# A GNN kernel on one NeuronCore: a new order of the instructions in its index stage

## The chip, the cores and the metric

The kernel runs on one NeuronCore of one Trainium2 chip. The metric is the device time of one execution in microseconds (us); the figure quoted is the median of the runs of one version. Nothing but the order in which instructions stand in three of the engines' queues is changed, so the question is one of waiting, not of work.

## The reference, cut to what matters

`x` is [512, 128], `adj` a sparse 0/1 matrix [512, 512], the edge table has one row of 128 numbers for each pair (i, j).

```
# layer 1: gated recurrent update of the nodes
agg[i]  = sum over j of adj[i,j] * x[j] * T[i,j]          # T = edge_table as [512, 512, 128]
gi = agg @ w_ih.T + b_ih ;  gh = x @ w_hh.T + b_hh
r = sigmoid(gi_r + gh_r) ; z = sigmoid(gi_z + gh_z) ; n = tanh(gi_n + r * gh_n)
x = layernorm(x + (1 - z) * n + z * x)
# layer 2: attention with 4 heads over the same neighbours
h = x @ W ; energy = leaky_relu(s_src[i] + s_dst[j]), masked by adj ; softmax ; h' = attention @ h
x = layernorm(x + h')
```

## The kernel before, in words

Nodes are laid out as four tiles t = 0 to 3 of 128 rows (one row to a partition). The kernel does not read the whole edge table. It lists the edges of each tile in up to 320 slots, builds one-hot matrices that map slots to rows (`rowhot`) and to columns (`colhot`), computes from them the row numbers in the edge table, and gathers those rows with ten indirect DMAs of 128 rows, one for each chunk of slots. Chunks 0 to 7 are two to a tile; chunks 8 and 9 hold the slots left over from tiles 0, 1 and 2, 3. `ORDER` (line 22) is the order in which the chunks are made, `IDX` (line 23) groups them for the seven index steps.

All of this is the **index stage**. Every engine has one queue, in an order written out by hand, and executes it in that order; semaphores tie the queues together. The steps that the text below names, with the helper's lines:

- TensorE: `base(t)` (L536, L537) sums the degrees of the rows ahead of each row of tile t. `turn(t)` (L545) transposes tile t of `adj` by four products with the identity. `ranks(t)` (L555) takes prefix sums along the turned tile. `select(k)` (L577) multiplies the positions by the row one-hots, four matmuls (eight narrower ones for k = 4 and 9); it waits for `colhot` of k-2, since two PSUM banks take turns. `index(e)` (L587 to L593) multiplies one-hots by index columns. `source_rows(c)` (L611) gathers rows of `x` for a chunk with 12 matmuls, `target_rows(k)` (L620) the one-hots of two, and `source_features(k)` is both for a group of chunks. `hidden(k, ...)` (L632) is a float32 product of `x` with gate k of the recurrent weights.
- VectorE: `keep_base(t)` (L990), `held_slots(t)` (L995), `row_onehot(t)` (L1000), `col_onehot(k)` (L1011, compares the result of `select(k)` with the slot numbers), `edge_index(e)` (L1019, hands the row numbers to GpSimd) and `split_x` (L1026, L1029, splits `x` in bfloat16 parts for `source_rows`).
- ScalarE: `bits(t)` (L374) and `keep_degree(t)` (L380) count the edges, `keep_turned(t)` (L385) copies what `turn(t)` left, `positions(t)` (L391) turns the output of `ranks(t)` into `posm`, `sums(t)` (L395) sums `adj` a second way, `keep_xr(k)` (L400) copies the gathered rows. Between these stand copies of the transposes of `x` (L410), of `w_hh` (L416) and of `w_ih` (L426), and `hn_sb` (L421).
- GpSimd: the ten gathers (L347), each after its `edge_index`.

At the end of the stage TensorE adds up the counts (L733), VectorE makes a flag of them (L1073 to L1077), and every engine reads the flag and branches (here always to the sparse case). The first work behind the branch are VectorE's products (L1162) of gathered edge rows and rows of `x`, and TensorE's `aggregate(0)` (L758), which follows `hidden(1)` (L742) in its queue. From there to the end the program is not touched.

## Time and profile before

| | |
|---|---|
| median of 3 runs | 65.69 us (65.69 to 66.09) |
| the profiled execution | 66.07 us, of which the span from first to last instruction is 64.3 us |
| mean granted TensorE clock | 0.977 of full |
| busy over the span | PE 44.2 us (69%), VectorE 40.6 (63%), ScalarE 27.4 (43%), GpSimd 13.1 (20%) |
| index stage on TensorE | from the first products at 5.7 us to `aggregate(0)` at 29.9 us |

Times inside the profile are us from the start of the span. In the timeline rows a line gives start, the time from the start of the first instruction to the end of the last, engine, source line, operation, what is written and read, shape, and how many instructions are merged; in square brackets stands how long the engine sat idle before it and what ended that idle time. TensorE's instructions overlap, so its steps are measured from the start of one to the start of the next.

### The profile page before, as it was taken

Reading aid. Unit: us, or ns where it says so; the run is one execution under the profiler, and the core shown is the slowest. Engines: PE = TensorE matmul, PEld = TensorE weight load, DVE = VectorE, ACT = ScalarE, POOL = GpSimd, SP = SyncE. Lnnn points to the kernel's source line nnn. Section 1 sums busy time; section 2 is a strip of 40 time slices with the busy share of each in tenths; the row PEclk is TensorE's granted clock in tenths of the full one; section 3 lists DMA queues with packets and bytes.
Section 4 is the critical chain, followed back from the end, with each engine's and each line's share of the span. In section 5 each row is a group of like instructions: output and inputs, shape, how many; then the busy total and the mean of one; then the engine's idle time right before and its main releaser. Section 6 shows DMA issues by size and latency. Waiting matters only on the chain.

```text
span 64.3 us, 1552 instructions
## 1 busy us (share of the span) xinstructions
PE 44.2 (69%) x569; PEld 38.5 (60%) x569; DVE 40.6 (63%) x155; ACT 27.4 (43%) x63; POOL 13.1 (20%) x26
## 2 busy tenths in 40 slices
PE   0002599993959497499999897994998989960000
PEld 0002469792848476496999674894986979950000
DVE  4877987956646460066005797697578937999640
ACT  0805447746029609472227662668184028000100
POOL 1920004828816557400000005000000000000000
PEclk9999999999999999999999999999999999999955
DMA  0676980110330111300000000000000141000023
GB/s 0 170 156 198 384 195 0 41 46 0 76 56 0 41 41 41 66 15 10 0 0 0 0 0 10 5 0 0 0 0 10 38 91 35 10 0 10 0 80 88
DMA packets 4617, 3.08 MB, mean 48 GB/s; under 512 B 2016, under 2 KB 3808, under 8 KB 4608
## 3 DMA queue, kind: packets, MB, share of 16 engines
q1 hardware_dynamic: 3488, 2.30, 12.4%
q0 software_dynamic: 320, 0.66, 4.4%
q10 hardware_dynamic: 800, 0.00, 0.7%
q8 instruction: 6, 0.10, 0.6%
q14 instruction: 3, 0.02, 0.1%
HBM read 2.43 MB, written 0.26 MB: 42 GB/s over the span
## 4 chain that ended last, share of the span: by engine, by line
DVE 30%; PE 27%; issue 22%; ACT 7%; DMA 5%; POOLq 3%; DVEq 1%; ACTq 0%
PE bank L577 8%; DMA adj_i<-in_adj 5%; PE bank L555 3%; PE bank L611 2%; DVE colhot L1011 2%; PE bank L587 2%; ACT h_parts L465 2%; ACT negm L395 2%; DVE prefix L1032 2%; DVE st L1140 2%; DVE x1n L1249 2%; PE bank L812 2%; POOLq L39 2%; DVE vals L1228 2%; DVE zmax L1216 1%
## 5 line engine op out<-in xcount | busy, mean ns | idle before, releaser
L347 POOL DMA_INDIRECT edge<-in_L_gnn_edge_table,eidx x10 | 9.9, 991 | 13.0 <-DVE eidx L1019 11.1
L611 PE MATMUL bank<-x_parts,colhot 128*128 128x128 bf16 x120 | 8.2, 219 | 0.2 <-ACT xr L400 0.2
L611 PEld LDWEIGHTS bank<-x_parts,colhot 128*128 128x128 f16 x120 | 7.3, 97 | 0.7 <-issue 0.4
L812 PE MATMUL bank<-h_parts,colhot 128*128 128x128 bf16 x120 | 7.6, 218 | 0.0
L812 PEld LDWEIGHTS bank<-h_parts,colhot 128*128 128x128 f16 x120 | 7.1, 96 | 0.2
L1011 DVE TENSOR_TENSOR colhot<-bank,slot_mid 128x512 f16<-128x512 f32 x8 | 5.5, 689 | 1.6 <-PE bank L577 1.6
L577 PE MATMUL bank<-rowhot,posm 128*128 128x128 f16 (+1 forms) x48 | 4.1, 242 | 0.7 <-DVE rowhot L1000 0.7
L632 PE MATMUL bank<-xT,whhT 128*128 128x128 f32 (+1 forms) x18 | 3.7, 326 | 1.1 <-ACT whhT L416 1.1
L391 ACT ACTIVATE posm<-bank,tot_in 128x512 f16<-128x512 f32 x3 | 2.1, 688 | 5.0 <-PE bank L555 5.0
L536 PE MATMUL bank<-prefix,upper 128*128 128x2 f16 x1 | 0.2, 163 | 5.7 <-DVE prefix L1032 5.7
L457 ACT ACT_TABLE_LOAD x3 | 3.8, 1283 | 0.1
L577 PEld LDWEIGHTS bank<-rowhot,posm 128*128 128x128 f16 x48 | 3.2, 125 | 0.9 <-DVE posm L1036 0.9
L400 ACT COPY xr<-bank 128x512 f32<-128x512 f32 (+1 forms) x6 | 3.2, 548 | 1.2 <-PE bank L620 1.2
L374 ACT ACTIVATE adj<-adj_i 128x512 f16<-128x512 int32 x4 | 2.5, 629 | 2.6 <-DMA adj_i<-in_adj 2.6
L587 PEld LDWEIGHTS bank<-jcol,colhot 128*128 128x128 f16 x40 | 2.0, 103 | 2.6 <-DVE colhot L1011 2.0
L361 POOL TENSOR_TENSOR rstd<-epsv,mhalf 128x2 f32<-128x2 f32 x1 | 1.0, 954 | 12.6 <-DVE epsv L1115 12.6
L536 PEld LDWEIGHTS bank<-prefix,upper 128*128 128x128 f16 x1 | 0.1, 102 | 5.7 <-issue 5.7
L453 ACT ACTIVATE spread<-mv,eps_col 128x2 f32<-128x2 f32 (+1 forms) x2 | 0.6, 297 | 6.8 <-DVE mv L1145 5.7
L587 PE MATMUL bank<-jcol,colhot 128*128 128x1 f16 x40 | 2.2, 167 | 1.8 <-DVE colhot L1011 1.7
L1162 DVE TENSOR_TENSOR eprod<-edge,xr 128x128 f32<-128x128 f32 x10 | 2.3, 284 | 1.8 <-ACT xr L400 1.8
L555 PE MATMUL bank<-step,adj_turn 128*128 128x512 f16 (+3 forms) x12 | 3.2, 412 | 0.0
L632 PEld LDWEIGHTS bank<-xT,whhT 128*128 128x128 f32 x18 | 2.4, 191 | 1.2 <-issue 1.2
(181 smaller groups left out, 106.0 us busy)
## 6 DMA issues: line engine op xcount, KB each, us to landing
adj_i<-in_adj SPq DMA_DIRECT2D x4, 256.0 KB, 4.9
x_parts<-in_x SPq DMA_DIRECT2D x1, 256.0 KB, 5.5
x1n<-x SPq DMA_DIRECT2D x4, 64.0 KB, 2.1
out<-out_sb SPq DMA_DIRECT2D x2, 128.0 KB, 2.0
whh_sb<-in_L_gnn_w_hh SPq DMA_DIRECT2D x1, 192.0 KB, 6.1
wih_sb<-in_L_gnn_w_ih SPq DMA_DIRECT2D x1, 192.0 KB, 5.9
edge<-in_L_gnn_edge_table,eidx POOLq DMA_INDIRECT x10, 2.8
wcat<-in_L_gnn_W SPq DMA_DIRECT2D x1, 64.0 KB, 5.9
```

The costliest lines, as they stand in the source:

```text
L347: nc.gpsimd.indirect_dma_start(out=edge[:, c], out_offset=None, in_=edge_table, in_offset=bass.IndirectOffsetOnAxis(ap=eidx[:, c:c + 1], a ...
L374: nc.scalar.activation(adj16[:, t], adj_i[:, t], ACT.Square, accum_out=tot_in[:, 3, t:t + 1])\
L400: nc.scalar.copy(xr[:, k].rearrange("p f h -> p (f h)")[:, 0:n], x_bank[k % 2][:, 0:n]).then_inc(s_xgc, 1)
L457: nc.scalar.activation(warm[:, k:k + 1], warm[:, 0:1], func)
L555: mm = nc.tensor.matmul(rank_bank[:, k * P:N], adj_turn[:, t - 1, k * P:(k + 1) * P], step16[:, 0:N - k * P], start=(k == 0), stop=(k == Q ...
L577: mm = nc.tensor.matmul(at, posm[:, t, jb::Q], src, start=True, stop=True)
L587: nc.tensor.matmul(idx_bank[:, c:c + 1], cols_at(jb, c), jcol[:, jb:jb + 1], start=(jb == 0), stop=False)
L611: nc.tensor.matmul(x_bank[k % 2][:, i * P:(i + 1) * P], cols_at(jb, c), x3[:, s, jb], start=(jb == 0 and s == 0), stop=(jb == Q - 1 and s ...
L632: return nc.tensor.matmul(at[:, cols], whhT[:, k], xT[:, ts.start:ts.stop].rearrange("h t p -> h (t p)"), start=(ts.start == 0), stop=(k = ...
L812: mm = nc.tensor.matmul(hg_at(c), cols_at(jb, c), h3[:, s, jb], start=(g == 0 and s == 0 and c % 4 == 0 and jb == 0), stop=False, skip_gro ...
L1011: nc.vector.tensor_tensor(colhot[:, :, slots_of(c)], src.rearrange("p (j s) -> p j s", j=Q), want.unsqueeze(1).broadcast_to([P, Q, P]), AL ...
L1162: nc.vector.tensor_tensor(eprod[:, c], edge[:, c], xg_at(c), ALU.mult).then_inc(s_ep, 1)
```

## The change

On TensorE the four transposes of `x` stand behind `ranks(2)` instead of behind `turn(2)`; `turn(3)`, `base(3)`, `select(4)` to `select(6)` and `ranks(3)` come ahead of the transposes of `w_hh` and of every `hidden` product; the ten selects and seven index steps are closer together; `hidden(0)` becomes one product of 512 columns directly ahead of `hidden(1)`; the small product of L728 moves behind `target_rows(1)`. On ScalarE the copies of the transposes of `x` and `w_hh` move behind `keep_turned(3)`, the two small scalings that make `a_bd` and the four `sums` are regrouped, and `keep_xr(0)` moves ahead of the copy of `w_ih`. On VectorE `split_x(2)` moves from the third place to behind `edge_index(3)`, and the two instructions for `bias_rz` move behind `edge_index(6)`. GpSimd's and SyncE's queues are as before.

```diff
@@ ScalarE
             keep_turned(2)
-            act.wait_ge(s_xTp, 1)
-            nc.scalar.copy(xT[:].rearrange("h t p -> h (t p)"), bank[0]).then_inc(s_xT, 1)
             bits(3)
             keep_degree(3)
             positions(2)
             keep_turned(3)
+            act.wait_ge(s_xTp, 1)
+            nc.scalar.copy(xT[:].rearrange("h t p -> h (t p)"), bank[0]).then_inc(s_xT, 1)
+            positions(3)
             act.wait_ge(s_hhp, 1)
             nc.scalar.copy(whhT[:].rearrange("h g p -> h (g p)"), bank[0][:, 0:3 * P]).then_inc(s_hhT, 1)
-            positions(3)
             bits(0)
+            act.wait_ge(s_ac, 16 * NH)
+            act.wait_ge(s_head, 1)
+            nc.scalar.activation(a_bd[:, 0], headmask[:], ACT.Copy, scale=a_col[:, 0:1])
+            nc.scalar.activation(a_bd[:, 1], headmask[:], ACT.Copy, scale=a_col[:, 1:2]).then_inc(s_abd, 1)
+            sums(0)
+            sums(1)
             act.wait_ge(s_hnp, 1)
             act.wait_ge(s_bias, 32)
             nc.scalar.activation(hn_sb[:].rearrange("h t p -> h (t p)"), bank[1], ACT.Identity, bias=bias_h[:, 2:3])\
                 .then_inc(s_hn, 1)
-            for t in range(2):
-                sums(t)
+            sums(2)
+            sums(3)
+            keep_xr(0)
             act.wait_ge(s_ihp, 1)
             nc.scalar.copy(wT[:].rearrange("h g p -> h (g p)"), bank[1]).then_inc(s_ihT, 1)
-            for t in range(2, Q):
-                sums(t)
...
             act.wait_ge(s_wap, 1)
             nc.scalar.copy(wa, bank[1][:, 0:2 * NH]).then_inc(s_wa, 1)
-            keep_xr(0)
             keep_xr(1)
@@ TensorE
             index(0)
             turn(2)
-            pe.wait_ge(s_x, 16)
-            for t in range(Q):
-                mm = nc.tensor.transpose(bank[0][:, t * P:(t + 1) * P], x_il[:, t], ident[:])
-            mm.then_inc(s_xTp, 1)
             index(1)
             base(2)
             select(2)
             select(3)
             ranks(2)
+            pe.wait_ge(s_x, 16)
+            for t in range(Q):
+                mm = nc.tensor.transpose(bank[0][:, t * P:(t + 1) * P], x_il[:, t], ident[:])
+            mm.then_inc(s_xTp, 1)
+            select(4)
+            turn(3)
+            base(3)
+            index(2)
+            select(5)
+            select(6)
+            ranks(3)
             pe.wait_ge(s_whh, 16)
             pe.wait_ge(s_xT, 1)
             for k in range(3):
                 mm = nc.tensor.transpose(bank[0][:, k * P:(k + 1) * P], whh_sb[:, k], ident[:])
             mm.then_inc(s_hhp, 1)
-            index(2)
-            select(4)
-            turn(3)
-            base(3)
+            index(3)
+            select(7)
+            index(4)
+            select(8)
+            source_rows(0)
+            select(9)
+            index(5)
             hidden(2, bank[1], range(0, 1))
-            index(3)
-            select(5)
-            select(6)
-            ranks(3)
             hidden(2, bank[1], range(1, 2))
+            index(6)
             hidden(2, bank[1], range(2, 3))
             hidden(2, bank[1], range(3, 4)).then_inc(s_hnp, 1)
-            index(4)
-            source_rows(0)
-            select(7)
-            select(8)
-            hidden(0, bank[0], range(0, 1))
-            hidden(0, bank[0], range(1, 2))
-            index(5)
-            select(9)
             source_rows(1)
             target_rows(0)
-            index(6)
+            source_rows(2)
             pe.wait_ge(s_wih, 32)
             pe.wait_ge(s_hn, 1)
             for k in range(3):
                 nc.tensor.transpose(bank[1][:, k * P:(k + 1) * P], wih_sb[:, k], ident[:])
             nc.tensor.transpose(bank[1][:, 3 * P:4 * P], wcat[:, 0:H], ident[:]).then_inc(s_ihp, 1)
-            source_rows(2)
-            hidden(0, bank[0], range(2, 3))
-            hidden(0, bank[0], range(3, 4))
...
             source_rows(3)
             target_rows(1)
+            pe.wait_ge(s_ihT, 1)
+            pe.wait_ge(s_abd, 1)
+            nc.tensor.matmul(bank[1][:, 0:2 * NH], wT[:, 3], a_bd[:].rearrange("p k n -> p (k n)"),
+                             start=True, stop=True).then_inc(s_wap, 1)
+            source_features(2)
             pe.wait_ge(s_wa, 1)
             pe.wait_ge(s_ones, 3)
             nc.tensor.matmul(bank[1][:, 0:H + 2 * NH], part128[:], wcat[:], start=True, stop=True).then_inc(s_cmp, 1)
-            source_features(2)
+            hidden(0, bank[0], range(Q))
             pe.wait_ge(s_wcc, 1)
             hidden(1, bank[1], range(Q))
@@ VectorE
             edge_index(0)
-            split_x(2)
-            edge_index(1)
             keep_base(2)
             held_slots(2)
+            edge_index(1)
+            row_onehot(2)
             col_onehot(2)
-            row_onehot(2)
             col_onehot(3)
-            edge_index(2)
             col_onehot(4)
             keep_base(3)
             held_slots(3)
-            edge_index(3)
+            edge_index(2)
             row_onehot(3)
             col_onehot(5)
             col_onehot(6)
+            edge_index(3)
+            split_x(2)
+            col_onehot(7)
             edge_index(4)
+            col_onehot(8)
+            col_onehot(9)
+            edge_index(5)
+            edge_index(6)
             dve.wait_ge(s_bias, 32)
...
-            col_onehot(7)
-            col_onehot(8)
-            edge_index(5)
-            col_onehot(9)
-            edge_index(6)
             dve.wait_ge(s_totp, 1)
```

## Rows read from the trace of the kernel before

**Rows 1.** The page: TensorE's busy tenths in 40 slices of 1.6 us.
```profile
PE   0002599993959497499999897994998989960000
```

**Rows 2.** Timeline of TensorE, 10 to 15 us: the part at the lower clock.
```profile
10.04 1.06 PE L683 MATMUL bank<-ident,x_parts 128*128 128x128 f32 x4
...
11.12 1.02 PE L577 MATMUL bank<-rowhot,posm 128*128 128x128 f16 x8
11.94 1.27 PE L555 MATMUL bank<-step,adj_turn 128*128 128x512 f16 x4
13.01 0.78 PE L693 MATMUL bank<-ident,whh_sb 128*128 128x128 f32 x3
...
13.87 0.44 PE L577 MATMUL bank<-rowhot,posm 128*128 128x64 f16 x8
14.14 0.39 PE L545 MATMUL bank<-ident,adj 128*128 128x128 f16 x4
```

**Rows 3.** Timeline of TensorE, 15 to 22 us.
```profile
15.68 0.46 PE L632 MATMUL bank<-xT,whhT 128*128 128x128 f32 x2 [1.12 <-ACT whhT L416]
...
16.13 0.62 PE L577 MATMUL bank<-rowhot,posm 128*128 128x128 f16 x8
16.58 0.71 PE L555 MATMUL bank<-step,adj_turn 128*128 128x512 f16 x4
17.12 0.89 PE L632 MATMUL bank<-xT,whhT 128*128 128x128 f32 x6
18.75 0.25 PE L587 MATMUL bank<-jcol,colhot 128*128 128x1 f16 x4 [0.74 <-DVE colhot L1011]
...
19.02 0.85 PE L611 MATMUL bank<-x_parts,colhot 128*128 128x128 bf16 x12
19.71 0.61 PE L577 MATMUL bank<-rowhot,posm 128*128 128x128 f16 x8
...
21.74 0.25 PE L587 MATMUL bank<-jcol,colhot 128*128 128x1 f16 x4 [0.92 <-DVE colhot L1011]
```

**Rows 4.** Timeline of TensorE, 23 to 30 us.
```profile
23.57 0.53 PE L721 MATMUL bank<-ident,wih_sb 128*128 128x128 f32 x3
...
24.74 0.66 PE L632 MATMUL bank<-xT,whhT 128*128 128x128 f32 x4
26.58 0.36 PE L728 MATMUL bank<-a_bd,wT 128*128 128x8 f32 x2 [1.18 <-ACT a_bd L432]
...
28.97 1.08 PE L632 MATMUL bank<-xT,whhT 128*128 128x512 f32 x2
29.88 1.08 PE L758 MATMUL bank<-xr,eprod 128*128 128x128 f32 x8
```

**Rows 5.** Timeline of ScalarE, 13 to 26 us.
```profile
13.31 0.69 ACT L391 ACTIVATE posm<-bank,tot_in 128x512 f16<-128x512 f32 x1 [0.74 <-PE bank L555]
14.57 0.59 ACT L385 CAST adj_turn<-bank 128x512 f16<-128x512 f32 x1 [0.57 <-PE bank L545]
...
18.82 0.69 ACT L391 ACTIVATE posm<-bank,tot_in 128x512 f16<-128x512 f32 x1 [3.29 <-PE bank L555]
...
24.25 0.59 ACT L426 COPY wT<-bank 128x512 f32<-128x512 f32 x1 [2.33 <-PE bank L722]
24.73 0.63 ACT L395 ACTIVATE negm<-adj_i 128x512 f32<-128x512 int32 x1
```

**Rows 6.** Timeline of VectorE, 10 to 30 us.
```profile
10.22 0.68 DVE L1029 TENSOR_TENSOR x_parts<-x_parts 128x512 f32<-128x512 f32 x1
...
16.67 0.68 DVE L1011 TENSOR_TENSOR colhot<-bank,slot_mid 128x512 f16<-128x512 f32 x1
18.01 0.69 DVE L1011 TENSOR_TENSOR colhot<-bank,slot_mid 128x512 f16<-128x512 f32 x1 [0.65 <-PE bank L577]
...
29.40 1.10 DVE L1162 TENSOR_TENSOR eprod<-edge,xr 128x128 f32<-128x128 f32 x5 [0.79 <-ACT xr L400]
```

**Rows 7.** Timeline of GpSimd: the last of the ten gathers.
```profile
25.51 0.96 POOL L347 DMA_INDIRECT edge<-in_L_gnn_edge_table,eidx  x1 [0.30 <-issue]
```

More of the change, by code:

```diff
@@ L422, in _ @@
                 .then_inc(s_hn, 1)
-            for t in range(2):
-                sums(t)
+            sums(2)
+            sums(3)
+            keep_xr(0)
             act.wait_ge(s_ihp, 1)
             nc.scalar.copy(wT[:].rearrange("h g p -> h (g p)"), bank[1]).then_inc(s_ihT, 1)
-            for t in range(2, Q):
-                sums(t)
-            act.wait_ge(s_ac, 16 * NH)
-            act.wait_ge(s_head, 1)
-            nc.scalar.activation(a_bd[:, 0], headmask[:], ACT.Copy, scale=a_col[:, 0:1])
-            nc.scalar.activation(a_bd[:, 1], headmask[:], ACT.Copy, scale=a_col[:, 1:2]).then_inc(s_abd, 1)
             act.wait_ge(s_wap, 1)
             nc.scalar.copy(wa, bank[1][:, 0:2 * NH]).then_inc(s_wa, 1)
-            keep_xr(0)
             keep_xr(1)
@@ L722, in _ @@
             nc.tensor.transpose(bank[1][:, 3 * P:4 * P], wcat[:, 0:H], ident[:]).then_inc(s_ihp, 1)
-            source_rows(2)
-            hidden(0, bank[0], range(2, 3))
-            hidden(0, bank[0], range(3, 4))
-            pe.wait_ge(s_ihT, 1)
-            pe.wait_ge(s_abd, 1)
-            nc.tensor.matmul(bank[1][:, 0:2 * NH], wT[:, 3], a_bd[:].rearrange("p k n -> p (k n)"),
-                             start=True, stop=True).then_inc(s_wap, 1)
             pe.wait_ge(s_basec, Q)
```

## The prediction

> **What bounds the kernel now.** I read the page's slices first, then the waits, then the timelines of TensorE, ScalarE and VectorE between 10 and 30 us, and last the chain of waits. The slices show TensorE nearly full from 10 us on, with holes between slices 10 and 17 [rows 1]: that is the index stage. Its timeline gives the holes their causes. The first `hidden` product sits idle 1.12 us for the copy of `w_hh`; two index steps sit idle 0.74 and 0.92 us for `colhot`; the small product of L728 sits idle 1.18 us for ScalarE [rows 3, 4]. Measured from start to start, that is to say from where the next instruction could have started, the holes are 1.22, 0.96, 1.13, 0.32 and 1.39 us: 5.0 us of the 19.84 us between the transposes of `x` at 10.04 and `aggregate(0)` at 29.88 [rows 2, 4]. The other 14.8 us is work.
>
> The stage matters because `aggregate(0)` starts the moment `hidden(1)` (0.91 us from 28.97) lets TensorE go. VectorE's products start at 29.40, 0.48 us ahead, and the branch is behind them [rows 4, 6]. So TensorE's queue sets when the sparse part starts, and everything behind it depends on what starts there. Its instructions are untouched, so what the stage gains or loses moves the end one for one, unless a gather is late.
>
> **The prices**, start to start. TensorE at the lower clock: two selects 0.82, `ranks` 1.07 [rows 2]; after 13.6 us the same two take 0.45 and 0.54 [rows 3], so the clock doubles there although the page reports it as granted throughout. Transposes of `x` 0.85 [10.04 to 10.89]; eight narrow selects 0.27 and `turn` 0.23 at the higher clock [rows 2]; two-chunk `index` 0.27, `source_rows` 0.69, one 128-column `hidden` 0.225 [rows 3]; three transposes of weights 0.61 before 13.6 us, 0.36 after [rows 2, 4]. VectorE's `col_onehot` follows another by 0.61 and its result is out after 0.70 [rows 6]. ScalarE's `positions` takes 0.69, `keep_turned` 0.59, a `sums` 0.61 [rows 5]. A signal costs 0.02 to 0.08 us, a matmul's own tail 0.16 to 0.31.
>
> **The change, walked step by step.** Nothing is added or removed, so the sum is where each queue now waits.
>
> *10.0 to 13.3.* `index(1)` is no longer covered by the transposes and waits for `edge_index(0)`: it starts at 10.35, a hole of 0.31. Then `index(1)`, `base(2)`, two selects (10.58), `ranks(2)` at 11.40 instead of 11.94, transposes of `x` 12.47 to 13.32. `positions(2)` starts at 12.77 instead of 13.31 [rows 5]. VectorE has its two `col_onehot` out by 12.99, with `split_x(2)` (0.68) gone from its way [rows 6].
>
> *13.3 to 15.8.* `select(4)` 13.32, `turn(3)` 13.70, `base(3)`, `index(2)` 14.00, `select(5)` 14.25. `select(6)` waits for `col_onehot(4)` (13.90 to 14.60): 14.64, a hole of 0.16. ScalarE copies the turned tile 14.13 to 14.72, in time for `ranks(3)` at 14.86, which was at 16.58 [rows 3]. The transposes of `w_hh` follow at 15.40; the copy of `x` they need is out at 15.21. The hole of 1.22 is gone, because nothing now stands behind that copy.
>
> *15.8 to 20.0.* `index(3)` 15.76. `select(7)` waits for `positions(3)` (15.65 to 16.34): 16.39, a hole of 0.47. `index(4)` waits for `edge_index(3)`: 16.81, 0.20. `select(8)` 17.08. `source_rows(0)` waits for the moved `split_x(2)` (16.68 to 17.36): 17.41, 0.10. `select(9)` 18.10. `index(5)` waits for `col_onehot(8)` (out at 18.66): 18.71, 0.34. Two `hidden`, `index(6)` 19.43, two `hidden`, ready 20.04. Here VectorE is as full as TensorE: five `col_onehot` and `split_x` between 15.3 and 19.3.
>
> *20.0 to 26.5.* `source_rows(1)`, targets, `source_rows(2)`, four transposes of weights (21.53 to 22.01). ScalarE has done `hn_sb` 20.24, `sums(2)`, `sums(3)` up to 22.14, so L733 waits 0.17 and starts at 22.18, against 26.80 before, since two `sums` and `a_bd` stood ahead of it after 24.73 [rows 5]. `source_rows(3)` and targets to 23.20; `keep_xr(0)` now stands ahead of the copy of `w_ih`, which is out at 23.23: L728 at 23.27, 0.07. `source_features(2)` to 24.29, L739 to 24.64, `hidden(0)` and `hidden(1)` at 0.91 each: `aggregate(0)` at 26.46.
>
> The holes are now 0.31 + 0.16 + 0.47 + 0.20 + 0.10 + 0.34 + 0.17 + 0.07 = 1.82 us in place of 5.02, so 3.20 less; work is 0.22 less (transposes of `w_hh` at the higher clock). 3.42 us in all. The flag would be out near 23.5 and VectorE's products could start near 25.9, the same 0.5 us ahead as before. The gathers don't bind: at 1.26 us each, the third can start at 15.4 and the last at 24.2 instead of 25.51 [rows 7], landing near 27, and its product stands some 8 us behind `aggregate(0)`. `bias_rz` costs nothing where it goes, for VectorE idles there.
>
> **The term that the walk leaves out.** Some of TensorE's signals come late. The records of the two selects that start at 16.13 end by 16.75, but the `col_onehot` that waits for the second starts at 18.01; `ranks(3)` ends by 17.29 in its records and `positions(3)` starts at 18.82 [rows 3, 5, 6]. That is 1.2 and 1.45 us that no step accounts for. It came where TensorE's queue stood at an index step waiting for `colhot`, and the walk above has more such waits, though shorter. I don't know its cause. Low end: nothing, as after 28 us, where no signal is late. High end: two delays of the size seen, 1.24 and 0.65, on the path, 1.9 us. I take 0.4 to 0.5, since the holes are shorter than those in which it showed.
>
> Sum against the profiled execution: 66.07 - 3.42 + 0.45 = 63.1. That execution is 0.38 over the median of the runs, which gives 62.7 beside the median of 65.69.
>
> **Rivals.** *A, holes go, few late signals* (as summed): 62.7, own range 62.0 to 63.4, chance 0.60. For it: all five holes have a named cause that the new order removes.
>
> *B, the two queues trade stalls.* Between 14 and 19.3 us TensorE and VectorE wait for each other at every select; one late signal there delays all that follows. For it: the 1.24 us seen, and that VectorE's slack is gone. Against it: before, the work put between was not enough either. At 1.3 to 1.9 us more than the walk: 63.6 to 64.2, middle 63.9; chance 0.27.
>
> *C, the gain is given back behind the branch.* A gather, the flag or ScalarE's `keep_xr(1)` (now behind L728's result) becomes the bound, and 2.8 us or more is lost: 65.1 to 66.0. Against it: each has at least 0.5 us of slack above. Chance 0.07.
>
> *D, slower: the clock.* TensorE runs at 1.2 GHz until 13.6 us, by the rows that double. If the new order put that off, each microsecond of full-rate work done at the lower clock costs another. The gain of 3.42 is gone once the rise comes behind `source_rows(0)`; if it came behind `index(6)`, 4.75 us of work would be doubled, 1.3 of which the holes would hide at best: 62.3 + 3.5 to 4.75 is 65.8 to 67.0, I take 66.8. Against it: TensorE is busy without a break from 7.5 to 13.6 in both orders but for 0.31 us, and an idle gap of 1.12 did not lower the clock. Chance 0.06. The Trainium skill, page "TensorE: Matmul & The Clock Gate", section "Part 4: PE-mode transpose", says that transposes don't count as activity for the clock. By that rule the `x` transposes, moved to just ahead of 13.6 us, could put off the rise. The trace speaks against it as far as it goes: the `w_hh` transposes filled 13.01 to 13.62 and the clock rose right behind them.
>
> **How the numbers follow.** Predicted: 62.7. The range leaves out C, D and the tail of B: 61.9 to 64.1. A change of under 1% (0.66 us) can't be told from none here. Faster by more: A, B and a little of C, 0.88; within 1%: the rest of C and a little of D, 0.07; slower: D, 0.05.
>
> **What would show it.** `ranks(3)` starting near 14.9, `positions(3)` near 15.7, `index(6)` near 19.5, L733 near 22.2, `aggregate(0)` near 26.5 (27 with late signals), and idle time of TensorE between 10 us and there of 2 to 2.5 us. B would show as waits of TensorE for `colhot` of over 0.5 us, with VectorE idle for L577 at the same time. C would show `aggregate(0)` early and its later steps waiting for `edge` or `xr`. D would show `ranks(3)` taking 1.07 us. I am wrong if a queue's wait that I have at zero (the copy of `x` for the `w_hh` transposes, `col_onehot(3)`) turns out to end last.

## The result and the profile after

| | kernel before | changed kernel |
|---|---|---|
| median of 10 runs, us | 65.69 (65.49 to 66.63) | 68.16 (67.33 to 69.43) |
| profiled execution, us | 66.07 | 67.86 |
| its span, us | 64.3 | 66.0 |
| `aggregate(0)` starts, us | 29.88 | 31.56 |

The changed kernel is slower by 3.0%: the ratio is 1.0301, 95% interval 1.0264 to 1.0337. (Ratios leave disturbed executions out, so a ratio isn't always the quotient of the medians beside it.) I had predicted 62.7 us.

The page of the changed kernel, the slices of TensorE and of its granted clock (40 slices of 1.65 us each):

```profile
PE   0003598997925999979999899795998989970000
...
PEclk9999999999996555899999999999999999999555
```

The four holes of [rows 1] between slices 10 and 17 have become one deep one, in slices 12 and 13, and behind it stand five slices at a reduced granted clock that were not there before. The same stretch in three windows. The columns are length, busy time and count for TensorE's matmuls, its weight loads, VectorE, ScalarE and GpSimd, then granted clock, DMA share and GB/s:

```profile
14.00:18.00 4.00, 3.54 (x62) 2.92 (x60) 3.90 (x10) 3.41 (x9) 2.03 (x3) 1.00 0.09 22
18.00:22.00 4.00, 2.06 (x35) 1.89 (x31) 1.44 (x4) 0.94 (x4) 2.42 (x3) 0.77 0.22 49
22.00:26.00 4.00, 4.00 (x37) 3.94 (x34) 0.62 (x3) 1.91 (x5) 3.09 (x4) 0.50 0.21 47
```

Up to 18 us the stage is as dense as planned. From 18 to 22 us TensorE (the first pair), VectorE (the third) and ScalarE (the fourth) all sit idle for about half of the time or more, and the walk gives all of them work there. From 22 us on TensorE is full, but its granted clock is 0.50, the lower level of 1.2 GHz. TensorE's timeline (start, duration, engine, line, operation, tile, idle time before it and what ended that):

```profile
14.87 0.71 PE L555 MATMUL bank<-step,adj_turn 128*128 128x512 f16 x4
...
16.86 0.24 PE L587 MATMUL bank<-jcol,colhot 128*128 128x1 f16 x4
...
17.11 0.39 PE L577 MATMUL bank<-rowhot,posm 128*128 128x128 f16 x4
...
18.13 0.42 PE L577 MATMUL bank<-rowhot,posm 128*128 128x64 f16 x8
20.48 0.27 PE L587 MATMUL bank<-jcol,colhot 128*128 128x1 f16 x4 [1.94 <-DVE colhot L1008]
...
26.59 0.43 PE L725 MATMUL bank<-tot_in,ones_f 128*128 128x8 f32 x2
...
28.45 0.39 PE L731 MATMUL bank<-a_bd,wT 128*128 128x8 f32 x2 [0.53 <-ACT wT L433]
...
29.79 1.88 PE L632 MATMUL bank<-xT,whhT 128*128 128x512 f32 x4
31.56 1.13 PE L755 MATMUL bank<-xr,eprod 128*128 128x128 f32 x8
```

`ranks(3)` at 14.87, `index(4)` at 16.86, `select(8)` at 17.11, `select(9)` at 18.13: the walk had 14.86, 16.81, 17.08 and 18.10. Then `index(5)` is idle 1.94 us for `colhot`, and starts at 20.48 where the walk had 18.71. VectorE's timeline tells why:

```profile
17.26 0.68 DVE L1008 TENSOR_TENSOR colhot<-bank,slot_mid 128x512 f16<-128x512 f32 x1
...
19.67 0.16 DVE L1016 TENSOR_SCALAR eidx<-bank 128x2 uint32<-128x2 f32 x1 [1.74 <-remote]
19.75 0.68 DVE L1008 TENSOR_TENSOR colhot<-bank,slot_mid 128x512 f16<-128x512 f32 x1
...
27.53 0.17 DVE L1070 COPY totals<-bank 128x8 f32<-128x8 f32 x1 [3.97 <-PE bank L725]
...
28.18 0.16 DVE L1074 SCALAR_TENSOR_TENSOR flag<-most,same 128x1 int32<-128x1 f32 x1
```

`eidx` reads what `index(4)` put into its bank. `index(4)` starts at 16.86 and its last instruction ends by 17.24 in its records; `eidx` starts at 19.67, and the idle time before it ended by "remote", that is by a semaphore event that the profile can't assign to any record that ends then. The `colhot` of 19.75 needs `select(8)`, whose records end by 17.50. So both results were there for over 2 us, and the waiting engine had not been told. The semaphore events give each case (the end of the record, then the time at which the signal was seen): `index(4)` ended 17.24, seen 19.65 (2.40 late); `select(8)` 17.50, seen 19.71 (2.21); `select(9)` 18.55, seen 19.90 (1.35); `index(6)` 22.11, seen 22.88 (0.77); `target_rows(0)` 24.67, seen 27.30 (2.64); the transposes with L721 26.80, seen 27.46 (0.66); L725 27.03, seen 27.51 (0.48). TensorE's other signals behind 12 us come within 0.03 us, and VectorE's and ScalarE's own never more than 0.01 late. (The kernel before has the same at a smaller size: nine signals between 11 and 28 us that are 0.17 to 1.45 us late, three of which the prediction names.) After 27.5 us there is none. ScalarE stands at the held signal of `target_rows(0)` with the copy of `w_ih` behind it:

```profile
27.32 0.58 ACT L400 COPY xr<-bank 128x512 f32<-128x512 f32 x1 [2.21 <-remote]
27.81 0.59 ACT L433 COPY wT<-bank 128x512 f32<-128x512 f32 x1
```

What goes on from 10.6 to 26.1 us and then no more is GpSimd's issue of the ten gathers. Four of them:

```profile
15.36 0.95 POOL L347 DMA_INDIRECT edge<-in_L_gnn_edge_table,eidx  x1 [2.31 <-DVE eidx L1016]
16.61 0.95 POOL L347 DMA_INDIRECT edge<-in_L_gnn_edge_table,eidx  x1 [0.30 <-issue]
17.87 0.95 POOL L347 DMA_INDIRECT edge<-in_L_gnn_edge_table,eidx  x1 [0.30 <-issue]
20.10 0.95 POOL L347 DMA_INDIRECT edge<-in_L_gnn_edge_table,eidx  x1 [1.28 <-DVE eidx L1016]
```

The three signals that are held around 18 us fall under the group of three gathers that are issued 0.30 us apart. A landing of the fourth gather of the kernel (issued at 16.61) is recorded at 19.645, and the first held signal is seen at 19.646. That coincidence doesn't come again: in a second trace of the same kernel (e1 below) the same signal is seen at 19.30, and no landing of a gather is recorded within 0.3 us of it (not every landing is recorded).

**Where the loss is.** The flag comes out at 28.34 in the changed kernel and at 28.22 before: four holes traded for one and for a low clock, at the same end. Both flags follow L725's signal (L733 before), which is due at 27.03 and seen at 27.51, and was due at 27.16 and seen at 27.39 before. Before, 1.66 us lay between flag and `aggregate(0)`. Now 3.2 us lie there, since L731, `source_features(2)`, L736 and both `hidden` stand behind the copy at 27.81. That is the 1.7 us of the profiles. It left two questions: do the gathers hold the signals, and what does the low clock cost?

### The profile page after: what moved, and what is told of

Same layout as the page of the kernel before. It is cut to its first block, busy times and chain, and to the rows that moved or that the text cites. A ratio compares the mean times of both kernels' runs of the same rounds, so it can differ in the third digit from the quotient of the medians.

```text
span 66.0 us, 1537 instructions
## 1 busy us (share of the span) xinstructions
PE 46.9 (71%) x563; PEld 40.5 (61%) x563; DVE 40.3 (61%) x155; ACT 27.3 (41%) x63; POOL 12.9 (19%) x26
## 4 chain that ended last, share of the span: by engine, by line
DVE 34%; issue 22%; PE 20%; DMA 9%; ACT 3%; POOLq 3%; another core or an unknown queue 3%; SPq 1%; DVEq 1%; ACTq 0%
DMA x_parts<-in_x 9%; DVE colhot L1008 6%; PE bank L611 4%; PE bank L632 3%; ACT h_parts L465 2%; DVE st L1137 2%; PE bank L577 2%; DVE x1n L1246 2%; PE bank L555 2%; PE bank L809 2%; POOLq L39 2%; DVE vals L1225 1%; DVE zmax L1213 1%; DVE zmax_f L1210 1%
## 5 line engine op out<-in xcount | busy, mean ns | idle before, releaser
L611 PE MATMUL bank<-x_parts,colhot 128*128 128x128 bf16 x120 | 9.6, 237 | 0.2 <-ACT xr L400 0.2
L611 PEld LDWEIGHTS bank<-x_parts,colhot 128*128 128x128 f16 x120 | 8.7, 109 | 0.8 <-issue 0.4
L577 PE MATMUL bank<-rowhot,posm 128*128 128x128 f16 (+1 forms) x48 | 4.5, 241 | 1.1 <-DVE rowhot L997 0.7
L577 PEld LDWEIGHTS bank<-rowhot,posm 128*128 128x128 f16 x48 | 3.4, 123 | 1.6 <-DVE posm L1033 0.9
L632 PE MATMUL bank<-xT,whhT 128*128 128x128 f32 (+1 forms) x12 | 4.3, 501 | 0.0
L1083 DVE SCALAR_TENSOR_TENSOR g_t<-g_r,hn_sb 128x256 f32<-128x256 f32 x2 | 0.8, 420 | 3.5 <-ACT g_r L442 3.5
```

Of the source, the lines that this page charges most:

```text
L577: mm = nc.tensor.matmul(at, posm[:, t, jb::Q], src, start=True, stop=True)
L611: nc.tensor.matmul(x_bank[k % 2][:, i * P:(i + 1) * P], cols_at(jb, c), x3[:, s, jb], start=(jb == 0 and s == 0), stop=(jb == Q - 1 and s ...
L632: return nc.tensor.matmul(at[:, cols], whhT[:, k], xT[:, ts.start:ts.stop].rearrange("h t p -> h (t p)"), start=(ts.start == 0), stop=(k = ...
```

## The experiments

The main theory (S, G, G2 and T in the expectations, as it grew more exact): gathers that GpSimd issues close together hold back TensorE's signals; without that the new order is worth what the walk gave. The rivals: the clock makes the loss (K); a signal is late because TensorE's queue stands idle at a wait behind it (Q); the place of `hidden(0)` behind the held copy makes it (H); the DMA traffic of the rows, whoever issues it, makes the delay (L); a gather holds signals for as long as it is in flight, whatever the gap to the next (G1). Ratios are against the kernel before on the same chip. The last column is of the profiled execution.

| run | edit | median, us (before) | ratio, 95% | `aggregate(0)`, us |
|---|---|---|---|---|
| e1_same | none | 67.52, one execution | | 31.04 |
| e2_gathers_late | gathers wait for the last index | 74.36, one execution | | 36.47 |
| e3_filler | 8 matmuls in the gap | 68.02 (66.89) | 1.0312, 1.0147 to 1.0477 | 30.98 |
| e4_hidden_first | `hidden(2)` ahead of `index(5)` | 69.17 (66.89) | none | 32.45 |
| e5_direct_new | plain transfers from SyncE | 62.59 (65.90) | 0.9506, 0.9464 to 0.9547 | 26.79 |
| e6_direct_old | the same in the kernel before | 64.71 (65.90) | 0.9816, 0.9762 to 0.987 | 28.58 |
| e7_hidden0_early | `hidden(0)` ahead of L720 | 67.82 (65.90) | 1.0306, 1.0245 to 1.0368 | 31.38 |
| e8_one_at_a_time | wait for each gather's landing | 69.56 (65.90) | 1.0499, 1.0384 to 1.0614 | 26.19 |
| e9_gap1_new | one `iota` behind each gather | 65.58 (65.88) | 0.9784, 0.9697 to 0.9871 | 29.06 |
| e10_gap2_new | two | 63.04 (65.88) | 0.9479, 0.94 to 0.9557 | 26.43 |
| e14_gap3_new | three | 63.79 (66.83) | 0.9647, 0.9593 to 0.9701 | 27.25 |
| e11_gap1_old | one, kernel before | 66.66 (65.88) | 1.0108, 1.0056 to 1.0161 | 32.75 |
| e13_gap2_old | two, kernel before | 65.75 (66.83) | 0.9973, 0.9932 to 1.0014 | 29.14 |
| e12_pool_plain_new | plain transfers from GpSimd | 61.82, one execution | | 25.46 |

**e1: the changed kernel again, for its clock.** No edit.

> The changed kernel unaltered, for a second trace of it. Theory S (late signals): index(4), select(8) and select(9) end by their records near 17.3 to 18.6 us and are seen by VectorE 1.3 to 2.4 us later, as in the first trace, and the gap of TensorE between select(9) and index(5) is about 2 us again. Theory K (clock): the granted clock falls to half after that gap again. In some executions the mean clock was 0.98, with a time like the others, so K alone can't be the whole loss: if this trace has no low stretch before 30 us, its late signals must be larger, with aggregate(0) at 31 us or later all the same.

It took 67.52 us with a mean granted clock of 0.982 in place of 0.911, and no low stretch before 63 us. The granted clock in its page's slices:

```profile
PEclk9999999999999999999999999999999999999975
```

From TensorE's timeline `index(5)` and `aggregate(0)`:

```profile
20.13 0.25 PE L587 MATMUL bank<-jcol,colhot 128*128 128x1 f16 x4 [1.86 <-DVE colhot L1008]
...
31.04 1.13 PE L755 MATMUL bank<-xr,eprod 128*128 128x128 f32 x8
```

The hole is there with the clock high, and `aggregate(0)` is 0.5 us earlier, out of 5.1 us that the walk was missed by. The clock falls behind the hole in some executions and not in others, and that is cheap: what TensorE does faster from 20 to 27 us here it spends waiting for the next held signal (that of `target_rows(0)` is due at 22.57 and seen at 26.83, 4.26 us late). As a main cause it is out.

**e2: all gathers behind the index stage.** On GpSimd, ahead of the loop of gathers:

```
+            pool.wait_ge(s_idx, len(IDX))
```

> The changed kernel with GpSimd waiting for all seven index steps before its first gather, so that no gather is issued or moves data in the index stage; the total will be some 8 to 12 us longer, which is not what is looked at. Theory G (the gathers hold up TensorE's signals): every signal of TensorE between 10 and 25 us is seen within 0.1 us of its matmul's end, index(5) starts near 18.8 us, and aggregate(0)'s predecessor hidden(1) ends near 26.5. Rival Q (the late signals come from TensorE's own queue standing at a wait, whatever GpSimd does): VectorE still sees index(4) and select(8) about 2 us late and TensorE idles about 2 us before index(5).

74.36 us, 6.8 over e1, where 8 to 12 had been expected. The timeline of TensorE in the index stage, then GpSimd's first and last gather, then ScalarE and VectorE under the gathers:

```profile
18.24 0.25 PE L588 MATMUL bank<-jcol,colhot 128*128 128x1 f16 x4
...
19.08 0.24 PE L588 MATMUL bank<-jcol,colhot 128*128 128x1 f16 x4
...
19.93 1.16 POOL L348 DMA_INDIRECT edge<-in_L_gnn_edge_table,eidx  x1 [16.44 <-DVE eidx L1017]
...
31.44 0.95 POOL L348 DMA_INDIRECT edge<-in_L_gnn_edge_table,eidx  x1 [0.30 <-issue]
...
34.21 0.48 ACT L401 COPY xr<-bank 128x384 f32<-128x384 f32 x1 [6.45 <-remote]
...
34.26 0.30 DVE L1078 TENSOR_TENSOR wcc<-wcat,bank 128x136 f32<-128x136 f32 x1 [10.62 <-remote]
```

With no gather about, `index(5)` and `index(6)` start at 18.24 and 19.08, TensorE is never idle for over 0.3 us between `select(9)` and there, and no signal is late. With ten gathers in a row 0.30 us apart, some signals come through in the midst (two at 27.05 and 27.09, 3.85 and 3.36 us late), and `target_rows(2)`, which ends at 24.55, is seen at 34.19, 9.64 us late. The last landing of the gathers is recorded at 34.15, and the two signals still held are seen within 0.1 us of it. The delay follows the gathers to another place, and the longest is longer in the longer row. This is the strongest single sign for the theory.

**e3: is it the idle queue?** Between `select(9)` and `index(5)`:

```
+            for _ in range(8):
+                nc.tensor.matmul(bank[1], ident16[:], step16[:], start=True, stop=True)
             index(5)
```

> The changed kernel with eight added matmuls of 512 columns (1.7 us at the full clock) into an unused bank between select(9) and index(5), where TensorE stood idle for 1.94 us. Theory Q (signals are held while TensorE has nothing to execute and stands at a wait) expects index(4)'s signal on time, near 17.3 us, no fall of the clock, and a total 1 to 3 us shorter than the changed kernel in spite of the added work. Theory G (gathers) expects the signals as late as before, near 19.6 us, so that the filler fills the gap for nothing or delays index(5) by little; the clock stays high, and the total is at most 1 to 1.5 us shorter. Theory K (clock alone) expects the late signals as they were and 3 us less from the low stretch.

68.02 us, ratio 1.0312: no better, no worse. TensorE's timeline and VectorE's late step:

```profile
17.99 2.22 PE L709 MATMUL bank<-step,ident 128*128 128x512 f16 x8
20.05 0.25 PE L587 MATMUL bank<-jcol,colhot 128*128 128x1 f16 x4
...
19.24 0.16 DVE L1018 TENSOR_SCALAR eidx<-bank 128x2 uint32<-128x2 f32 x1 [1.70 <-remote]
```

2.2 us of extra matmuls cost nothing, so the hole is real idle time; the signals are as late with TensorE busy throughout (seen 19.21 to 19.47), so its queue standing idle isn't their cause. The granted clock stayed up (mean 0.987) and the time didn't move beyond the wide interval, where K had expected 3 us: the clock is out as the main cause a second time.

**e4: other work into the hole.** The four `hidden(2)` ahead of `index(5)`:

```
-            index(5)
             hidden(2, bank[1], range(0, 1))
             hidden(2, bank[1], range(1, 2))
-            index(6)
             hidden(2, bank[1], range(2, 3))
             hidden(2, bank[1], range(3, 4)).then_inc(s_hnp, 1)
+            index(5)
+            index(6)
```

> The changed kernel with the four hidden(2) products (0.9 us of work at the full clock) moved ahead of index(5) and index(6), into the gap, as the old order had float32 products ahead of its waits. Theory Q: the signals of select(8) and index(4) come nearer to their records' ends and the total is 1 to 2.5 us shorter than the changed kernel. Theory G: signals as late as before, index(5) where it was, near 20.5 us, total 0.5 to 1 us shorter as 0.9 us of work moved into the gap.

69.17 us; the four executions spread from 67.67 to 70.74 and give no ratio. The signals were as late (seen 19.41 to 19.66), and `aggregate(0)` came at 32.45 in a profile that has a low clock from 28.7 to 32.1. No gain can be seen, where the theory had expected 0.5 to 1 us, and no more follows from it.

**e5 and e6: the same rows without indirect gathers**, in the new order and in the old. SyncE moves the ten blocks as plain transfers at the same points; which rows the index names is left out, so the values of `edge` are others:

```
-            for e in range(len(IDX)):
-                pool.wait_ge(s_idx, e + 1)
...
+            for e in range(len(IDX)):
+                sp.wait_ge(s_idx, e + 1)
+                for c in IDX[e]:
+                    sp.dma_start(edge[:, c], edge_table[c * P:(c + 1) * P]).then_inc(s_edge[c], 16)
```

> The changed kernel with the ten indirect gathers of GpSimd replaced by ten plain transfers of the same size from SyncE's queue, at the same waits; they fetch fixed rows of the edge table, so the gather by index is left out and the output differs. Theory G (GpSimd's indirect gathers in flight hold up TensorE's signals): all signals of TensorE are seen within 0.1 us of their end, index(6) starts near 19.4 us, aggregate(0) near 26.5 to 27 us, and the total is 62 to 63.3 us: the walk of the prediction comes true. Rival L (any transfer that lands in SBUF at that time holds them up): signals are late by 1 to 3 us as in the changed kernel, aggregate(0) at 30 us or later, total 66.5 to 68.

> The same replacement in the kernel before (the gather by index left out). Theory G: no late signals, the stall of 0.65 us before the col_onehot at 18.01 goes and with it 0.5 to 1.5 us of the index stage; total 64.3 to 65.3, which is 1.5 to 3 us over e5_direct_new: the order change is worth that where no signal is held. Rival L: total unchanged within 0.5 us and no gain of e5 over e6.

62.59 and 64.71 us, beside 65.90. No signal of TensorE is late in either. The new order's timeline of TensorE:

```profile
18.98 0.25 PE L586 MATMUL bank<-jcol,colhot 128*128 128x1 f16 x4
...
22.75 0.36 PE L724 MATMUL bank<-tot_in,ones_f 128*128 128x8 f32 x2 [0.15 <-ACT negm L394]
...
26.79 1.13 PE L754 MATMUL bank<-xr,eprod 128*128 128x128 f32 x8
```

The pair splits the result. By the ratios to the kernel before (1.0301, 0.9506, 0.9816, of some 65.8 us), the new order is worth 2.0 us where nothing is held, and the gathers cost 5.2 us in the new order and 1.2 us in the old. (The last two take in what plain transfers save otherwise; e10 needs no such reserve.)

**e7: less work behind the held copy.** `hidden(0)` moved from behind L736 to ahead of the transposes of `w_ih`:

```
+            hidden(0, bank[0], range(Q))
             pe.wait_ge(s_wih, 32)
...
-            hidden(0, bank[0], range(Q))
             pe.wait_ge(s_wcc, 1)
```

> The changed kernel with the one product hidden(0) (0.91 us) moved from behind L736 to ahead of the transposes of w_ih, where TensorE waits for held signals. Theory H (once the signals of about 27 us are released, what counts is how much TensorE work still stands in the queue; the new order left 0.9 us more there): 0.7 to 1.0 us faster than the changed kernel, 66.4 to 67.2. Rival E (the loss was made earlier, by the stall near 19 us, and carried through): no gain, within 0.3 us of the changed kernel.

67.82 us, ratio 1.0306. TensorE's timeline:

```profile
28.32 0.39 PE L732 MATMUL bank<-a_bd,wT 128*128 128x8 f32 x2 [0.36 <-ACT wT L433]
...
30.21 1.13 PE L632 MATMUL bank<-xT,whhT 128*128 128x512 f32 x2 [0.39 <-DVE wcc L1077]
```

`hidden(1)` now waits 0.39 us for `wcc`: the chain copy, L732, ScalarE's copy, L737, `wcc` is behind the held signal whatever TensorE has done by then. H, which had 0.7 to 1.0 us of gain, is out.

**e8: one gather in flight at a time.** Behind each gather:

```
+                    pool.wait_ge(s_edge[c], 16)
```

> The changed kernel with GpSimd waiting for each gather to land before it issues the next, so that never two are in flight; the last lands near 37 to 39 us instead of 28.7. Theory G2 (it takes overlapping gathers, a train 1.26 us apart, to hold a signal for long): holds of at most about 2.5 us, mostly under 1.5, index(6) before 20.5 us, the flag before 26 us, but the products of the last chunks wait for their gathers, total 66 to 69. Rival G1 (one gather in flight is enough): signals are held as long as before, several by 2 us or more, and the total is 69 or more.

69.56 us (66 to 69 had been expected), but the index stage is the walk's. From GpSimd's timeline a gather that waited for the landing of the one before, from TensorE's `index(6)` and `aggregate(0)`, from VectorE's a product of the sparse part:

```profile
16.35 0.95 POOL L347 DMA_INDIRECT edge<-in_L_gnn_edge_table,eidx  x1 [1.78 <-DMA edge<-in_L_gnn_edge_table,eidx]
...
19.24 0.24 PE L588 MATMUL bank<-jcol,colhot 128*128 128x1 f16 x4
...
26.19 1.13 PE L756 MATMUL bank<-xr,eprod 128*128 128x128 f32 x8
...
37.68 0.29 DVE L1160 TENSOR_TENSOR eprod<-edge,xr 128x128 f32<-128x128 f32 x1 [3.04 <-DMA edge<-in_L_gnn_edge_table,eidx]
```

`aggregate(0)` at 26.19, with the same ten indirect gathers. The time is lost later, as the last gather starts at 37.84 and the products wait for their rows. Small delays are left: most signals that fall due near the end of a gather's instruction on GpSimd are seen 0.2 to 0.5 us after that end (due 17.25, instruction ended 17.30, seen 17.66; the largest, due 14.26, instruction ended 14.57, seen 14.99, is 0.74 us late). So one gather by itself holds a little. The long delays need the next gather close behind; e10, below, shows that it may be issued before the one before has landed.

**e9, e10, e14: a gap behind each gather**, as `iota` into a tile that nobody reads (the run's n is 1, 2 and 3). Nothing of the computation is left out:

```
+                    for i in range(n):
+                        nc.gpsimd.iota(spacer[:, n * c + i], [[1, CAP]], base=0, channel_multiplier=0,
+                                       allow_small_or_imprecise_dtypes=True)
```

> The changed kernel with one small GpSimd instruction (an iota of 320 columns into unused memory, 0.40 us in the trace of before) behind each gather, so that a train of gathers runs at about 1.6 us a piece with some 0.65 us between them, instead of 1.26 with 0.30. Theory T (a TensorE signal that falls in the last third of a gather's instruction or up to 0.4 us behind it is held; if the next gather starts within that time the hold goes on, which is how a train holds signals for 2 to 4 us): no hold over 1 us, index(6) before 20.5 us, aggregate(0) near 27 us, last gather landed near 31 us, total 62.5 to 64.0 us, faster than the kernel before. Rival G1 (the holds follow from gathers in flight up to their landing, about 2.8 us each): with 1.6 us a piece two are still in flight all the time, the signals are held as long as in the changed kernel, total 67 to 69.

> The same with two such instructions behind each gather, about 2.0 us a piece. Theory T: no hold over 1 us, and as fast as e9 within 0.5 us as long as the last gather, near 29 to 31 us with its data by 34, is in time for its product; total 62.5 to 64.5. Rival G1: holds somewhat shorter than in the changed kernel but still 2 us and more, total 66 to 68.

> The changed kernel with three such instructions behind each gather, about 2.3 us a piece: the last gather is issued near 31.5 us and its data are there near 34.3, when its product is due at about 34.6. Theory T (the gap behind a gather is what counts, and at 0.95 us it was wide enough): 62.5 to 63.3, like e10_gap2_new within 0.5 us. If gaps of 0.95 us still held signals that counted, 61.9 to 62.4. If the last gathers become the bound, 63.5 to 65.

One `iota` (0.6 us between gathers): 65.58 us, with signals still held, up to 2.04 us; L735 ends at 23.82 and is seen at 25.13. That is a miss for T, which had 62.5 to 64.0 and no hold over 1 us. Two (0.94 us): **63.04 us, ratio 0.9479, faster than both kernels** (all four executions, 62.27 to 63.53, lie below every one of the kernel before, 65.55 and more). No signal is over 0.8 us late; the largest delay, 0.77 us, is of one due at 13.43 under the gather of 12.86 to 13.83. GpSimd issues a gather every 1.9 us here, while each takes longer than that to land (the last 3.03 us), so the next is always issued before it has landed: G1, which had holds of 2 us and more, is out. Its GpSimd and TensorE timelines:

```profile
17.03 0.97 POOL L348 DMA_INDIRECT edge<-in_L_gnn_edge_table,eidx  x1 [0.17 <-issue]
18.01 0.76 POOL L352 IOTA spacer<- 128x320 f16 x2
18.94 0.96 POOL L348 DMA_INDIRECT edge<-in_L_gnn_edge_table,eidx  x1 [0.17 <-issue]
...
28.46 0.97 POOL L348 DMA_INDIRECT edge<-in_L_gnn_edge_table,eidx  x1 [0.17 <-issue]
...
18.40 0.25 PE L591 MATMUL bank<-jcol,colhot 128*128 128x1 f16 x4
...
22.39 0.36 PE L729 MATMUL bank<-tot_in,ones_f 128*128 128x8 f32 x2 [0.15 <-ACT negm L399]
...
26.43 1.13 PE L759 MATMUL bank<-xr,eprod 128*128 128x128 f32 x8
```

`aggregate(0)` at 26.43, where the walk had 26.46. The gathers end 3.3 us later than in the changed kernel (the last starts at 28.46 instead of 25.12), and that costs nothing.

Three (1.29 us): 63.79 us, ratio 0.9647, `aggregate(0)` at 27.25. T had 62.5 to 63.3, so this is a miss too. The last gathers don't bind, for VectorE waits for none of their rows. The traces of e14 and e10 show where its 0.82 us go, VectorE's timeline of e14:

```profile
18.93 0.69 DVE L1012 TENSOR_TENSOR colhot<-bank,slot_mix 128x512 f16<-128x512 f32 x1 [0.54 <-PE bank L581]
...
25.73 0.30 DVE L1081 TENSOR_TENSOR wcc<-wcat,bank 128x136 f32<-128x136 f32 x1 [1.53 <-PE bank L740]
```

`select(9)` is due at 18.36, under the gather of 17.56 to 18.53, and seen at 18.91, which puts `index(6)` at 19.84 instead of 19.45. The product of L740 is due at 25.24, under the gather of 24.34 to 25.31, and seen at 25.71, and `hidden(1)` waits for `wcc`. Each costs about 0.4 us. So a wider gap doesn't end the hold of the single gather (up to 0.93 us in e14); what it costs depends on which signals fall under one.

**e11, e13: the gap in the kernel before.** The same edit in the old order, n of 1 and 2.

> The kernel before with one such instruction behind each gather. Theory T: its late signals go too (the 1.24, 1.45 and 0.65 us near 17 to 21 us), total 64.3 to 65.3, as the version without gathers had 64.71; the new order with the same spacing is then 1 to 2 us faster. Rival G1: 65.7 to 66.5, no gain or a little loss.

> The kernel before with two small GpSimd instructions behind each gather (about 1.9 us a piece), the control to e10_gap2_new, which took 63.04. If the new order is itself worth what the walk gave it and the plain-transfer pair showed (2.1 us), this is 64.3 to 65.3. If e10's gain came from the spacing alone, whatever the order, this is 62.5 to 63.5. If the spacing helps only the new order, because the old one had other work between a signal and its use, and the spaced gathers delay the last ones, it is 65.5 to 66.7, as e11_gap1_old was 66.66.

66.66 us, slower by 1.1%, where T had expected a gain: a miss. Its one trace is of an execution of 69.3 us with the low clock at 15.6 to 19.0 and at 29.3 to 32.7 us, and doesn't show why the others are slower. With two: 65.75 beside 66.83, ratio 0.9973 with the interval across 1. From TensorE's timeline of e13:

```profile
25.80 0.36 PE L732 MATMUL bank<-a_bd,wT 128*128 128x8 f32 x2 [1.18 <-ACT a_bd L436]
...
29.14 1.13 PE L762 MATMUL bank<-xr,eprod 128*128 128x128 f32 x8
```

The old order keeps its hole for `a_bd`, 1.18 us as in [rows 4]. `aggregate(0)` is 0.7 us earlier than in the profiled execution of the kernel before, which is itself 0.38 us over its median. Spacing alone gives the old order nothing that can be measured; 65.75 lies in the range written down for the case that it helps only the new order (65.5 to 66.7). At equal spacing the ratios to the kernel before are 0.9479 and 0.9973, so the new order is worth 5% there, 3.2 us. The pair without indirect gathers gave 2.0 us; no run says where the other 1.2 come from.

**e12: plain transfers from GpSimd.** As e5, but on the queue of the gathers; the index is left out again:

```
-                    nc.gpsimd.indirect_dma_start(
-                        out=edge[:, c], out_offset=None, in_=edge_table,
-                        in_offset=bass.IndirectOffsetOnAxis(ap=eidx[:, c:c + 1], axis=0)).then_inc(s_edge[c], 16)
+                    nc.gpsimd.dma_start(edge[:, c], edge_table[c * P:(c + 1) * P]).then_inc(s_edge[c], 16)
```

> The changed kernel with the ten gathers replaced by ten plain transfers of the same size that GpSimd issues from its own queue (fixed rows of the edge table, the gather by index is left out and the output differs). If any transfer whose descriptors GpSimd writes holds TensorE's signals, signals are late as in the changed kernel wherever transfers stand less than about 0.4 us apart, total 65 to 69. If only the indirect form does it, all signals are on time and the total is 62 to 63.5.

61.82 us, a little under the 62 to 63.5 expected. GpSimd's timeline, then TensorE's:

```profile
18.65 1.59 POOL L347 DMA_DIRECT2D edge<-in_L_gnn_edge_table  x3 [0.29 <-DVE eidx L1014]
...
21.44 0.36 PE L723 MATMUL bank<-tot_in,ones_f 128*128 128x8 f32 x2 [0.15 <-ACT negm L393]
...
25.46 1.13 PE L753 MATMUL bank<-xr,eprod 128*128 128x128 f32 x8
```

Three transfers in 1.59 us, closer together than the gathers ever are, on the same engine, with as many bytes (0.66 MB in 320 packets on the same queue), and no signal is late. It takes the indirect form. What in it does the holding isn't separated: the reading of the index, rows that lie apart instead of in one block, or the 0.95 us that each takes on GpSimd instead of 0.53. Part of the early `aggregate(0)` may be the clock, whose full level begins at 11.41 us in this execution, and at 14.27 in e5, whose `aggregate(0)` comes at 26.79.

## Why the prediction was wrong, by its steps

*What bounds the kernel.* Right. But for e8, whose last gathers come late, and for e9 and e13, which are 0.1 us apart, an earlier `aggregate(0)` in the table is an earlier end of the profiled execution. e10 has it 3.45 us before the kernel before, and its profiled execution takes 66.07 - 62.78 = 3.29 us less.

*10.0 to 18.1 us.* Right to 0.16 us up to the transposes of `x` (12.62 for 12.47), and to 0.08 from `select(4)` on, `select(9)` included (18.13 for 18.10).

*18.1 to 26.5 us.* Wrong in the changed kernel from `index(5)` on (20.48 for 18.71, `index(6)` 21.77 for 19.43, `aggregate(0)` 31.56 for 26.46). As a walk of the queues it was right: e8 has 19.24 for `index(6)`, e10 has L733's step at 22.39 for 22.18, and `aggregate(0)` comes at 26.19 in e8, 26.43 in e10, 26.79 in e5. The totals of e5 and e10, 62.59 and 63.04, stand beside 62.7. That e10 meets 26.46 to 0.03 us is in part luck: in it the full clock begins at 11.90 us instead of 13.32, which puts `ranks(3)` at 14.22 for 14.86, and small holds and waits take that back.

*The late signals.* This is the step that failed. I took 0.4 to 0.5 us and 1.9 at most; by e5 it was 5.2 us. The late signals of the kernel before were in the rows, and I had written that they came where TensorE's queue stood at an index step and that I didn't know why. The rows don't bear that out: the two fell due at 16.75 and 17.29 us, while TensorE was at work until 18.0 [rows 3]. Instead of looking for what else ran then, I tied their size to the length of TensorE's holes, and shorter holes made a small term. The runs put their size to the gathers: three 0.30 us apart hold for up to 2.4 us, five for up to 4.3, ten for up to 9.6. The old order loses only 1.2 us to them. Its transposes and `hidden` products stand between a `select` and its use, and the new order takes these out from between and leaves `index(4)`, `select(8)` and `select(9)` each with a consumer that is waiting; that this makes the difference is argued and not shown, as no run changes it alone but e4, which showed no gain.

*Rival B* named the place and the kind (waits for `colhot` of over 0.5 us with VectorE idle for L577), with a price of 1.3 to 1.9 us over the walk; it was three times that. Its own words against it, that what was put between had not been enough before either, don't fit e6, by which the old order had lost only 1.2 us.

*Rival C* had the rest of the picture: the chain behind the branch. I priced it by work (0.5 us of slack each) and not by held signals, which delayed ScalarE's copy of `w_ih`: it is out at 28.40 for 23.23.

*Rival D*, the only one on the right side, was wrong. The clock's full level begins at 13.32 us in the trace of the changed kernel, ahead of the 13.57 of before, in the midst of the `x` transposes (12.62 to 13.57). Over all traces it begins at 10.11 to 14.27 us in the new order and at 12.21 to 13.57 in the old, so executions of one order differ by up to 4 us, and the new order isn't the later one. By the rule of the Trainium skill, page "TensorE: Matmul & The Clock Gate", section "Part 4: PE-mode transpose", that transposes don't count as activity, the moved transposes could have put it off; in this trace they didn't, and the spread leaves the rule itself open. The clock did fall, from 20.15 to 26.97 us, behind the hole of 1.94 us; in e1 it did not fall behind one of 1.86. It cost about 0.5 us.

*The range.* 61.9 to 64.1 was made of the walk and a delay of at most 1.9 us. The high end of the unknown was taken from two events that the old order happened to show, and that was no bound on a cause I couldn't name.

## What to carry to other kernels

Before a trace is walked, compare the end of each matmul's record with the start of what waits for it. If consumers come late and their releaser is "remote", find what runs in those stretches alone, and price the delay by that. Where GpSimd issues indirect gathers beside a chain of TensorE and VectorE, try about 0.9 us between them, if their rows aren't needed soon. Independent TensorE work between each signal and its use may help as well, but no run here shows it. And try an order again once the gathers are spaced, since one that was slower by 3% here became faster by 5%.

## What the runs showed of the hardware

Indirect gathers of 128 rows, issued by GpSimd 0.30 us apart, hold back the signals of TensorE, and of no other engine in these traces, by up to 2.4 us in a group of three (changed kernel), 4.26 us in a group of five (e1) and 9.64 us in a row of ten (e2); held ones mostly come through together. At a gap of 0.94 us the delay stays under 0.8 us (e10), and a wider gap leaves as much (0.93 us in e14, 0.74 in e8). Plain transfers of the same size, from SyncE or from GpSimd, hold none: in e5, e6 and e12 no signal of TensorE is over 0.03 us late. The Trainium skill, page "Perfetto Trace Analysis", section "Per-instruction lifecycle: what the profiler-reported window actually captures", says that a matmul's reported end is an estimate and that the signal leaves and travels behind it; the traces agree that this part lies outside the record, usually under 0.03 us and here up to 9.64.

Open stays what inside the chip holds them, what releases them, why a gap of 0.6 us isn't enough, and why e11 lost 1.1%.
